# A selective-scan and ternary-projection kernel: the first tile's side work placed at other steps

**Trace summary.** The page is one execution under the profiler, slowest core; times in us unless marked ns, Lnnn a source line. Parts: engine busy times, 40 slices in busy tenths (PEclk is TensorE's granted clock), DMA queues, the critical chain, the costliest instruction groups (busy, mean ns, idle before and its releaser), DMA issues. The chain is left out here.

```text
span 119.4 us, 1625 instructions; the slowest of 8 cores (118.0 to 119.4 us)
## 1 busy us (share of the span) xinstructions
PE 105.0 (88%) x456; PEld 78.4 (66%) x456; DVE 101.4 (85%) x268; ACT 85.0 (71%) x199; POOL 91.1 (76%) x60
## 2 busy tenths in 40 slices
PE   6989969969993799999669999956999999999980
PEld 6964316759682687857458976834678788679620
DVE  2046998899939998996999999999999998999481
ACT  4025879699689688999959999994999897202110
POOL 0009897798995799999999999997999985763300
PEclk9999999999999769999967999999999999999998
DMA  3986260059784871000000000000000000000004
GB/s 47 244 254 242 90 261 0 11 172 211 162 313 178 253 174 41 5 0 0 0 0 0 3 0 0 0 3 0 3 5 0 0 0 0 3 0 0 0 0 176
DMA packets 3531, 8.51 MB, mean 71 GB/s; under 512 B 273, under 2 KB 817, under 8 KB 3522
## 3 DMA queue, kind: packets, MB, share of 16 engines
q1 hardware_dynamic: 3522, 8.41, 24.5%
HBM read 7.85 MB, written 0.56 MB: 70 GB/s over the span
## 5 line engine op out<-in xcount | busy, mean ns | idle before, releaser
L662 PE MATMUL early_drive<-diag_b,duT 128*128 128x256 f32 x128 | 35.0, 401 | 4.8 <-DVE early_decay L849 4.2
L341 POOL TENSOR_TENSOR drive<-du,b_rows 128x1024 f32<-128x1024 f32 x16 | 37.6, 2361 | 1.5 <-DVE du L831 1.4
L685 PE MATMUL y_sum<-weighted,front 128*128 128x256 f32 x128 | 32.8, 389 | 0.0
L495 ACT ACTIVATE decay<-own_delta,a_pos 128x256 f32<-128x256 f32 x64 | 29.5, 463 | 3.6 <-DVE weighted L870 3.0
L479 ACT ACTIVATE early_decay<-reach,a_pos 128x256 f32<-128x256 f32 x64 | 31.6, 496 | 0.0
L355 POOL TENSOR_TENSOR weighted<-weighted,c_rows 128x1024 f32<-128x1024 f32 (+1 forms) x13 | 28.5, 2189 | 3.1 <-DVE weighted L870 3.0
L662 PEld LDWEIGHTS early_drive<-diag_b,duT 128*128 128x128 f32 x128 | 24.3, 199 | 10.0 <-DVE early_decay L849 5.8
L849 DVE SCALAR_TENSOR_TENSOR early_decay<-early_decay,early_drive 128x256 f32<-128x256 f32 x64 | 25.7, 411 | 4.2 <-ACT early_decay L479 3.6
L870 DVE TENSOR_TENSOR_SCAN weighted<-decay,drive 128x512 f32<-128x512 f32 x24 | 29.2, 1217 | 0.0
L685 PEld LDWEIGHTS y_sum<-weighted,front 128*128 128x128 f32 x128 | 24.5, 195 | 5.7 <-issue 1.7
L799 DVE SCALAR_TENSOR_TENSOR conv<-decay,front,conv 128x511 f32<-128x511 f32 (+5 forms) x9 | 5.8, 657 | 5.9 <-ACT conv L431 5.7
(11 more groups left out here) (110 smaller groups left out, 145.3 us busy)
## 6 DMA issues: line engine op xcount, KB each, us to landing
c_rows<-bc_scratch SPq DMA_DIRECT2D x4, 512.0 KB, 15.0
b_rows<-bc_scratch SPq DMA_DIRECT2D x3, 512.0 KB, 11.5
w_ff<-in_w_ffn SPq DMA_DIRECT2D x1, 1024.0 KB, 7.7
gate<-in_rows SPq DMA_DIRECT2D x1, 1024.0 KB, 5.1
x1T<-in_xT SPq DMA_DIRECT2D x1, 512.0 KB, 19.3
out<-x1b SPq DMA_DIRECT2D x2, 256.0 KB, 2.1
front<-in_front SPq DMA_DIRECT2D x1, 450.5 KB, 7.2
front<-in_front SPq DMA_DIRECT2D x1, 397.0 KB, 4.0
```

Of the source, the lines that this page charges most:

```text
L341: pool.tensor_tensor(drive[:, group % DRIVE_RING], du[:, et % 2, BEFORE:].unsqueeze(1).broadcast_to([P, GN, OWN]), b_rows[:, g * GN:(g + 1 ...
L495: last = act.activation(decay[:, pair % DECAY_RING, half:half + OWN], own_delta[:, et % 2, :], ACT.Exp, scale=a_pos[:, et, n:n + 1])
L662: last = pe.matmul(early_drive[:, pair % 2, c * PN * P:(c + 1) * PN * P], duT[:, et % 2, c, :], diag_b[:, g, c, j:j + PN, :].rearrange("p ...
L685: last = pe.matmul(y_sum[:, 0:OWN], ident, weighted[:, group % WEIGHTED_RING, pair % PG * PN + i, :], start=False, stop=(p == NP - 1 and i ...
```

**Old kernel.**

| what | value |
|---|---|
| median of 3 runs | 121.74 us (121.23 to 122.2) |
| the profiled execution's own time | 121.2 us |
| its span, slowest core | 119.4 us (118.0 to 119.4 over the cores) |
| PE busy | 105.0 us (88%) |
| VectorE (DVE) busy | 101.4 us (85%) |
| GpSimd (POOL) busy | 91.1 us (76%) |
| ScalarE (ACT) busy | 85.0 us (71%) |

**Task.**

```python
z  = layernorm(x).T                                    # over the last axis of x; the gate
xi = in_proj_w @ ctx.T                                 # [B, DI, L]
u  = silu(causal_depthwise_conv4(xi) + conv_b)
dt_lo, Bm, Cm = split(x_proj_w @ u)
delta = softplus(dt_proj_w @ dt_lo + dt_proj_b)
for t in range(L):                                     # the scan
    state = state * exp(delta_t * A) + (delta_t * u_t) * B_t
    y_t = sum_n(state * C_t)
x1 = x + ((y + D * u) * silu(z)).T
q  = where(w > thr, 1, where(w < -thr, -1, 0))         # thr = 0.7 * mean|w| of a row
out = x1 + layernorm(x1) @ q.T + bias
```

**Patch.** Only places in the loops change; no operation is added or dropped. On ScalarE the four ternary copies go from steps 2, 5, 10, 15 to 4, 9, 12, 16; the gate's seed from 10 to 6; tile 1's softplus from steps 6 and 7 to 7 and 8; its own_delta copy from 11 to 14 and duT copy from 14 to 15; the gate's first half from 19, 20, 22, 24 to 19, 21, 25, 27. On VectorE tile 1's log_max, delta, du and reach come one step later. On TensorE tile 1's dt is projected after pair 2 instead of 3, its du turned after pair 6 instead of 7, and the ternary blocks come at pairs 3 to 7 instead of 1 to 6. On GpSimd the gate's first product comes at group 9 instead of 8, behind the drive of group 8 and the weighting of group 5. Tiles 2 and 3 keep their steps.

```diff
-POOL_GATE_AT = (8, 12)
+POOL_GATE_AT = (9, 12)
...
-ACT_SLOT = {"exponent": 6, "logarithm": 7, "own_delta": 11, "copy_duT": 14}
+ACT_SLOT = {"absolute": 6, "exponent": 6, "logarithm": 7, "own_delta": 11, "copy_duT": 14}
 DVE_SLOT = {"log_max": 7, "delta": 8, "du": 9, "reach": 9, "take_y": 14, "last_take_y": 12}
 
-ACT_FIRST = {"own_delta": 3, "seed": 10, "ternary": {2: 0, 5: 1, 10: 2, 15: 3}}
-SIGMOID_AT = {19: (0, 0), 20: (0, 1), 22: (0, 2), 24: (0, 3), 34: (1, 0), 36: (1, 1), 38: (1, 2), 40: (1, 3)}
-DVE_FIRST = {"stats": 3}
-PE_FIRST = {"ternary": {1: (1, (0, 1)), 2: (1, (2, 3)), 3: (2, (0, 1)), 4: (2, (2, 3)), 5: (3, (0, 1)),
-                        6: (3, (2, 3))}}
+ACT_FIRST = {"absolute": 7, "exponent": 7, "logarithm": 8, "own_delta": 14, "copy_duT": 15}
+OWN_DELTA_FIRST, SEED_FIRST = 3, 6
+TERNARY_AT = {4: 0, 9: 1, 12: 2, 16: 3}
+SIGMOID_AT = {19: (0, 0), 21: (0, 1), 25: (0, 2), 27: (0, 3), 34: (1, 0), 36: (1, 1), 38: (1, 2), 40: (1, 3)}
+DVE_FIRST = {"log_max": 8, "delta": 9, "du": 10, "reach": 10}
+STATS_FIRST = 3
+TERNARY_BLOCKS = {3: (1, (0, 1)), 4: (1, (2, 3)), 5: (2, (0, 1, 2, 3)), 6: (3, (0, 1)), 7: (3, (2, 3))}
...
-FIRST_PROJECT_DT = 3
+PE_FIRST = {"project_dt": 2, "turn_du": 6}
...
@@ TensorE's loop
-                if et + 1 < ET:
-                    if p == (PE_SLOT["project_dt"] if et > 0 else FIRST_PROJECT_DT):
-                        project_dt(et + 1)
-                    if p == PE_SLOT["turn_du"]:
-                        turn_du(et + 1)
-                if et == 0 and p in PE_FIRST["ternary"]:
-                    turn_ternary(*PE_FIRST["ternary"][p])
+                slot = PE_FIRST if et == 0 else PE_SLOT
+                if et + 1 < ET and p == slot["project_dt"]:
+                    project_dt(et + 1)
+                if pair in TERNARY_BLOCKS:
+                    turn_ternary(*TERNARY_BLOCKS[pair])
+                if et + 1 < ET and p == slot["turn_du"]:
+                    turn_du(et + 1)
```

More of the change, by code:

```diff
@@ L577, in _ @@
                     make_decay(k - DECAY_LAG)
+                slot = ACT_FIRST if et == 0 else ACT_SLOT
                 if et + 1 < ET:
-                    if n == ACT_SLOT["exponent"]:
+                    if n == slot["absolute"]:
                         absolute_x(et + 1)
+                    if n == slot["exponent"]:
                         exponent(et + 1, 0)
-                    if n == ACT_SLOT["logarithm"]:
+                    if n == slot["logarithm"]:
                         logarithm(et + 1, 0)
-                    if n == ACT_SLOT["own_delta"]:
+                    if n == slot["own_delta"]:
                         copy_own_delta(et + 1)
-                    if n == ACT_SLOT["copy_duT"]:
+                    if n == slot["copy_duT"]:
                         copy_duT(et + 1)
[L588 to L594, removed]
+                if k == OWN_DELTA_FIRST:
+                    copy_own_delta(0)
+                if k == SEED_FIRST:
+                    seed_rstd(0, ET)
+                if k in TERNARY_AT:
+                    copy_ternary(TERNARY_AT[k])
                 if k in SIGMOID_AT:
@@ L959, in _ @@
                         weight(pair)
+                slot = DVE_FIRST if et == 0 else DVE_SLOT
                 if et + 1 < ET:
-                    if n == DVE_SLOT["log_max"]:
+                    if n == slot["log_max"]:
                         log_max(et + 1)
-                    if n == DVE_SLOT["delta"]:
+                    if n == slot["delta"]:
                         round_off(et + 1)
                         make_delta(et + 1)
-                    if n == DVE_SLOT["du"]:
+                    if n == slot["du"]:
                         make_du(et + 1)
-                    if n == DVE_SLOT["reach"]:
+                    if n == slot["reach"]:
                         make_reach(et + 1)
-                if et == 0 and n == DVE_FIRST["stats"]:
+                if k == STATS_FIRST:
                     gate_stats_of(range(ET - 1, ET))
```

**After the run.** Run time went down by 0.65%.

| kernel | median | slowest core's span, profiled execution |
|---|---|---|
| before | 121.94 us (20 runs) | 119.4 us |
| changed | 121.20 us (20 runs) | 119.4 us |

The ratio of the changed kernel to the one before is 0.9935, 95% interval 0.9915 to 0.9956, so about 0.8 us of 121.94. Disturbed executions are left out of the ratio. The two profiled executions took 121.2 us each: they show where time moved, not the difference of the medians.

What follows compares the result with a forecast made beforehand. VectorE was taken to bound the kernel between about 30 and 101 us; 2.7 us saved less a new 1.8 us gate wait leaves 0.9, so 121.74 - 0.9 = 120.8 us, 119.5 to 121.7 us in 8 of 10 cases.

Steps and rivals of the forecast that it cites:

- the new wait: Before VectorE's y product of tile 0: wanted at 64.05 us, gate ready at 65.8, so a new wait of 1.8 us.
- the forecast's case in which the gate holds nobody up: Strongest way to more: the gate product's new place on GpSimd delays nobody, all 2.7 us arrive, 119.0 us.
- GpSimd's sum: GpSimd's gate, drive and weighting end at 67.6 us in any order; less 1.8 us for the earlier seed, gate at 65.8.
- VectorE's saving: VectorE's gaps of 3.6 us before early sums shrink, so it reaches its later work about 2.7 us earlier.
- the 2.08 us at step 7: VectorE's gap there, from ScalarE's ternary copy and tile 1's softplus ahead of the decays; 1.1 us counted back.
- The 1.08 us at step 23: VectorE's gap there, ended by ScalarE's decay, should go with the wider gate.
- The 0.5 us near step 15: VectorE's wait there should go with the du turn at pair 6.
- behind it VectorE is full again, so that reaches the end: After the gate wait VectorE has no gaps, so the remaining 0.9 us shortens the whole kernel to 120.8 us.

**Why the prediction came out, and where its steps were off.**

**The forecast was 120.8 us (121.74 less 0.9); the kernel took 121.20 us, 0.9935 of the kernel before, 0.8 us less.** The size and the range held, and so did the place of the new wait, VectorE's wait for GpSimd's gate. That the 0.9 us met the 0.8 is in part luck: the forecast took one core's gaps for the kernel, did not look at TensorE's clock, and had nothing coming back behind the new wait.

**The main cause of the small gain is the gate product's new place on GpSimd.** VectorE reached the y product of tile 0 2.2 us before GpSimd had its gate ready. With the gate product alone back at its old group, the changed kernel took 118.95 us, 0.979 of the kernel before, and the wait was gone on all eight cores; the forecast's case in which the gate holds nobody up had 119.0 us. In the kernel before, the same move alone cost 1.9 us (123.47 against 121.58).

**GpSimd's sum was right.** Predicted: its row of work to the gate ends at the same time in any order, less the 1.76 us that it no longer waits for the seed, so the gate at 65.8 us, which is 37.9 us behind VectorE's first early sum (27.94 us) on the core that was read. On seven of eight cores the y product, released by the gate, began 37.9 us behind it. On the slowest core the gate ended at 65.8 us too, but by two things that cancel: that core began its early sums 0.4 us earlier and waited 0.49 us for b_rows. That row of work really carries the time: with the seed late again, at step 12, the y product came 2.0 us later and the kernel took 123.94 us.

**VectorE's saving was under-sized, to no effect.** Predicted: 1.1 of the 2.08 us at step 7 back, 2.7 us in all, and a gate wait of 1.8 us. Measured against the same core: 3.64 us of gaps (2.08, 0.48 and 1.08) became 0.56 us (0.22 and 0.17, and 0.17 before log_max), 3.1 us in all, and the gate wait was 2.17 us on most cores. The difference is the same 0.9 us, as the gate, not VectorE, set the start.

**Two causes were named wrongly.** The 1.08 us at step 23 was given to the wider spacing of the gate's first half; with its sigmoid close together again the gap stayed closed, and the time was 120.92 us. The 0.5 us near step 15 was given to the du turn at TensorE's pair 7; cores of the very same execution that kept TensorE's full clock did not have it, and had 0.83 to 0.85 us at step 23 instead of 1.08.

**The step "behind it VectorE is full again, so that reaches the end" failed on half of the cores.** The gate wait makes TensorE idle for 1.9 to 2.5 us, and behind it four of eight cores had a low clock (0.75 on core 0 from 66 to 72 us) and VectorE waited 0.8 to 0.9 us for an early drive. So the 0.9 us won ahead of the y product of tile 0 were given back there: from VectorE's first early sum to the last y product the slower kind of core takes 83.5 to 83.6 us in the profiled execution before, and 83.5 us after. Cores that kept the full clock had no such wait. With the seed late again, all eight cores had a low clock there and all eight waited, 0.7 to 0.9 us at 0.72 to 0.76 of full and 1.45 us at 0.51 to 0.57. That the clock causes the wait is read from these comparisons; the try to remove it by small matmuls overran (4.18 us of them) and took 121.55 us, so its price stays open.

**What the 0.8 us are made of: TensorE's clock in the kernel before, which the forecast did not look at.** The core whose gaps were read, the slowest, reached the y product 38.81 us behind its first early sum. On four other cores that stretch was 37.6 us, and there the changed kernel, at 37.9 us, is 0.3 us slower; the forecast's own sum would have said so, a gate at 37.9 us against a y product at 37.6. The 1.2 us between the two kinds come from TensorE: it had waited 2.79 us for ScalarE's ternary copy, and on some cores its granted clock was then 0.57 to 0.64 of full from 40 to 44 us. With that idle stretch filled with matmuls to 1.00 us, and nothing else moved, the kernel before took 120.85 us (0.990), with 37.6 to 37.7 us on all cores. The changed kernel waits 1.22 us in that place, and its clock is full there. The lists of spans agree: over 28 executions of the kernel before and 17 of the changed one, cores at full clock (0.994 and above over the whole span) took 118.0 us before and 118.3 us after, and cores between that and 0.967 took 119.0 us in both. Cores at 0.967 or below took 120.1 us before, were the slowest in 19 of 28 executions, and do not occur after. These are what the change took away. The slowest span falls by 0.5 us in these lists, from 119.9 to 119.4; they go with medians of 121.58 and 121.84 us for the kernel before, where the 0.8 us are counted from 121.94, so the size is known to some tenths only.

**What to carry to other kernels.**

When side work on several engines is moved, put the new time of each product beside the new time at which it is wanted: here VectorE was made faster by 3.1 us and lost 2.2 of them again, since two operations of 2.4 us were put ahead of the gate on GpSimd. On several cores, read the same stretch on all of them before pricing a gap, since the slowest core's extra gaps may be the clock's and not the schedule's. An idle TensorE off the critical path can be dear: look at what clock it comes back with.

**What was not expected of the hardware.**

- After about the same idle stretch of TensorE (busy 1.2 us of 4), four cores were granted full clock in the next four and four 0.57 to 0.64, in one execution of one program; with 3.0 us busy of 4 all eight were at full clock in that place.
- Once the first low stretch was prevented, the later one (60 to 66 us) did not appear either, though nothing was added to TensorE there: over eight executions 62 of 64 cores were at 0.994 or above. Why is open; in the profiled execution of the kernel before only two of the four cores with the first low stretch had the second.
- The time of eight cores is that of the unluckiest: the kernel before had cores at full clock at 118.0 us in 27 of 28 executions and yet took a median near 121.7 us, the slowest core's span being 119.9 us; with the idle filled the slowest span was 118.2 us.
- Eighteen fp32 matmuls of 128 columns, written by one call each, ran as 36 instructions in 4.18 us at full clock.
